# Image 0's keys in two PSUM places instead of one, in a fused linear-attention and convolution kernel

**Trace summary.** How to read it: one execution, slowest core, us unless ns; L and a number is a source line. 1 busy time by engine, 2 the same in 40 slices (tenths; PEclk the granted TensorE clock), 3 DMA queues, 4 the chain that set the end, 5 groups by cost and what they waited for, 6 DMA issues and landing times.

```text
span 1632.6 us, 25426 instructions
## 1 busy us (share of the span) xinstructions
PE 1589.8 (97%) x8860; PEld 1325.1 (81%) x8860; DVE 1503.4 (92%) x2230; ACT 1139.7 (70%) x1768; POOL 84.9 (5%) x92
## 2 busy tenths in 40 slices
PE   8887999999999999999999999999999999999998
PEld 7666888888888888888888888888888888888665
DVE  5767799998999999999999989999899999999997
ACT  3455777777888788877888778887787656664432
POOL 2000000100001000010000000010000100000000
PEclk9998999999999999999999999999999999999999
DMA  9976489777889779887888869887788866875686
GB/s 332 318 260 223 144 289 286 250 260 225 297 277 288 228 262 296 261 277 234 263 287 279 277 204 304 274 269 260 222 299 253 249 190 208 248 204 171 205 240 157
DMA packets 87148, 411.13 MB, mean 252 GB/s; under 512 B 9712, under 2 KB 14064, under 8 KB 62704
## 3 DMA queue, kind: packets, MB, share of 16 engines
q1 hardware_dynamic: 77376, 343.25, 58.4%
q0 software_dynamic: 9072, 66.06, 20.2%
q10 hardware_dynamic: 576, 0.20, 0.0%
HBM read 275.25 MB, written 133.17 MB: 250 GB/s over the span
## 4 chain that ended last, share of the span: by engine, by line
PE 77%; DVE 16%; issue 5%; DMA 1%; ACT 1%; DVEq 0%; ACTq 0%
PE conv_ps L641 13%; PE conv_ps L643 13%; PE conv_ps L642 13%; PE gram_ps L748 10%; PE gram_ps L776 6%; PE wide_ps L725 5%; PE wide_ps L641 3%; PE wide_ps L642 3%; PE conv_ps L696 3%; PE wide_ps L643 3%; DVE win_lo L1298 2%; DVE x_parts L1155 2%; PE gram_ps L781 1%; PE wide_ps L714 1%; DMA x_pair<-in_x 1%
## 5 line engine op out<-in xcount | busy, mean ns | idle before, releaser
L641 PE MATMUL conv_ps<-win_hi,wc_hi 128*128 128x512 f32 x1104 | 464.0, 420 | 0.0
L643 PE MATMUL conv_ps<-win_hi,wc_lo 128*128 128x512 f32 x1104 | 440.2, 399 | 0.0
L642 PE MATMUL conv_ps<-win_lo,wc_hi 128*128 128x512 f32 x1104 | 440.1, 399 | 0.0
L921 ACT ACTIVATE et<-wide_ps 128x512 f32<-128x512 f32 x256 | 152.0, 594 | 195.3 <-PE wide_ps L725 194.8
L748 PEld LDWEIGHTS gram_ps<-xt,et 128*128 128x128 f32 x2048 | 248.3, 192 | 15.0 <-issue 4.2
L748 PE MATMUL gram_ps<-xt,et 128*128 128x129 f32 x2048 | 251.8, 275 | 2.6 <-issue 1.6
L643 PEld LDWEIGHTS conv_ps<-win_hi,wc_lo 128*128 128x128 f32 x1104 | 207.8, 188 | 52.5
L642 PEld LDWEIGHTS conv_ps<-win_lo,wc_hi 128*128 128x128 f32 x1104 | 208.9, 189 | 41.6 <-issue 1.9
L641 PEld LDWEIGHTS conv_ps<-win_hi,wc_hi 128*128 128x128 f32 x1104 | 208.2, 189 | 42.3 <-issue 1.9
L953 ACT ACTIVATE win_hi<-points 128x1024 fp32r<-128x1024 f32 x184 | 195.1, 1060 | 60.3 <-DVE points L1293 46.0
L1298 DVE TENSOR_TENSOR win_lo<-points,win_hi 128x1024 fp32r<-128x1024 f32 x184 | 224.3, 1219 | 3.7 <-ACT win_hi L953 3.7
(11 more groups left out here) (191 smaller groups left out, 2309.3 us busy)
## 6 DMA issues: line engine op xcount, KB each, us to landing
xt<-in_x_turned SPq DMA_DIRECT2D x128, 516.0 KB, 3.8
x_ring<-in_x SPq DMA_DIRECT2D x128, 512.0 KB, 7.9
out<-far_sum SPq DMA_DIRECT2D x63, 1024.0 KB, 6.2
out<-stage POOLq DMA_DIRECT2D x63, 1024.0 KB, 11.8
x_pair<-in_x SPq DMA_DIRECT2D x114, 512.0 KB, 7.4
x_tile<-in_x SPq DMA_DIRECT2D x48, 1152.0 KB, 5.5
x_tile<-in_x SPq DMA_DIRECT2D x16, 1088.0 KB, 5.1
x_tile<-in_x SPq DMA_DIRECT2D x4, 512.0 KB, 12.0
```

The costliest lines, as they stand in the source:

```text
L641: pe.matmul(ps_out, w_hi, m_hi, start=start, stop=False)
L642: pe.matmul(ps_out, w_hi, m_lo, start=False, stop=False)
L643: return pe.matmul(ps_out, w_lo, m_hi, start=False, stop=stop)
L921: act.activation(et[:, s % 2, h, :, :], et_banks[h].rearrange("n (s c) -> n s c", c=CH), ACT.Identity).then_inc(et_ready, 1)
```

**Timings so far.**

| | before |
|---|---|
| median of three runs | 1635.42 us |
| the runs | 1633.93 to 1635.6 us |
| profiled execution, its own time | 1634.44 us |
| profiled execution, span | 1632.6 us |
| PE busy | 1589.8 us (97%) |
| DVE busy | 1503.4 us (92%) |
| ACT busy | 1139.7 us (70%) |
| chain that ended last, PE | 77% |

**Task.**

```python
k = softmax(k, axis=-1)                          # over the 16384 pixels
context = einsum('bhdn,bhen->bhde', k, v)
out = einsum('bhde,bhdn->bhen', context, q)
...
x = x + attention(group_norm(x))                 # 1x1 projections, 4 heads of 32
x = x + conv3x3(group_norm(x))
```

**Change tried.** The keys of image 0 get two places: those of even blocks stay in the first two banks of `wide_ps`, those of odd blocks lie in the first two banks of `conv_ps`. The keys of block s then wait for the exponential of block s - 2 rather than s - 1; those of block 1 wait until the head's sum has been copied out of `conv_ps`, and that copy (`add_cov` 0, 0) moves to the front of the list. From block 16 on the keys have one place, as before.

```diff
--- before.py
+++ after.py
@@ -156,13 +156,13 @@
 
 def first_step_events():
 
-    out = [("load_turned", 2), ("load_tile", 0), ("load_tile", 1), ("load_turned", 0), ("load_turned", 1)]
+    out = [("load_turned", 2), ("load_tile", 0), ("load_tile", 1), ("load_turned", 0), ("load_turned", 1), ("add_cov", 0, 0)]
     pending = iter(range(BLOCKS))
     for b in range(BLOCKS):
         out += {12: [("mean", 1), ("deviation", 1)], 13: [("variance", 1), ("eps", 1)]}.get(b, [])
         out += [("key", b + 1), ("turn", b, 0)] if b else [("turn", b, 0), ("key", b + 1)]
         out += [("max", b + 1), ("evict", b, 0), ("exp", b + 1)]
-        out += [("gram", b - 1), ("add_gram", b - 1)] if b else [("add_cov", 0, 0)]
+        out += [("gram", b - 1), ("add_gram", b - 1)] if b else []
         out += [("scale_key", 1)] if b == 14 else []
         out += [("moments", 1)] if b == 11 else []
         out += [("split_low", b - 1)] if b > HEAD_BLOCKS else []
@@ -381,7 +381,8 @@
         conv_ps = ps("conv_ps", [CH, CONV_BANKS, HALF])
         wide_ps = ps("wide_ps", [CH, 4, HALF])
         gram_ps = ps("gram_ps", [CH, HALF])
-        key_ps = wide_ps[:, 0:2, :].rearrange("c h n -> c (h n)")
+
+        key_places = [b[:, 0:2, :].rearrange("c h n -> c (h n)") for b in (wide_ps, conv_ps)]
         et_banks = (wide_ps[:, 2, :], wide_ps[:, 3, :])
 
 
@@ -499,6 +500,9 @@
 
             return groups_until(q) + sum(1 for group in groups_of(q) if group[-1] < max(b, HEAD_BLOCKS if q == 0 else 0))
 
+        def key_place(s):
+            return key_places[s % 2 if s < BLOCKS else 0]
+
         def rows_of(image, t):
             p, r = divmod(t, TILES)
             return image[p, :, r * TILE_ROWS * WIDTH:(r + 1) * TILE_ROWS * WIDTH]
@@ -703,8 +707,14 @@
             def key(s):
                 if s % BLOCKS == 0:
                     pe.wait_ge(wk_ready, s // BLOCKS + 1)
-                if s:
+                if s > BLOCKS:
                     pe.wait_ge(exp_ready, s)
+                elif s >= 2:
+                    pe.wait_ge(exp_ready, s - 1)
+                elif s:
+
+                    pe.wait_ge(cov_added, 1)
+                key_ps = key_place(s)
                 pe.wait_ge(ring_loaded[s % RING], 16 * (s // RING + 1))
                 if s >= FIRST_PARTED:
                     pe.wait_ge(key_lo_ready, s - FIRST_PARTED + 1)
@@ -906,7 +916,7 @@
             def exp_block(s):
                 b = s % BLOCKS
                 act.wait_ge(max_ready, s + 1)
-                act.activation(e_block[:, s % 2, :], key_ps, ACT.Exp, bias=neg_max[:, b % 4:b % 4 + 1],
+                act.activation(e_block[:, s % 2, :], key_place(s), ACT.Exp, bias=neg_max[:, b % 4:b % 4 + 1],
                                scale=-1.0).then_inc(exp_ready, 1)
                 if b:
                     act.activation(alpha[:, b % 4:b % 4 + 1], neg_max[:, (b - 1) % 4:(b - 1) % 4 + 1], ACT.Exp,
@@ -1136,7 +1146,7 @@
                 if s:
                     dve.wait_ge(max_ready, s)
                 dve.wait_ge(key_done, s + 1)
-                dve.tensor_scalar(e_block[:, s % 2, :], key_ps, 1.0, neg_max[:, before:before + 1],
+                dve.tensor_scalar(e_block[:, s % 2, :], key_place(s), 1.0, neg_max[:, before:before + 1],
                                   ALU.mult, ALU.min, accum_out=neg_max[:, b % 4:b % 4 + 1]).then_inc(max_ready, 1)
 
             def add_gram(s):
```

**Estimate beforehand.** In image 0's stretch, transfers were taken as the floor and 9.3 us of waits as the ceiling. Two terms, 2 + 2 = 4 us off 1635.4, gave an expected 1631.3 us, range 1627.3 to 1634.6.

**Outcome.**

| | before | after |
|---|---|---|
| median | 1634.08 us (10 runs) | 1629.28 us (10 runs) |
| lowest to highest | 1631.92 to 1635.6 us | 1626.93 to 1631.31 us |
| profiled execution, its own time | 1634.44 us | 1626.93 us |
| profiled execution, span | 1632.6 us | 1625.1 us |

A forecast was written before the change was run, and what follows sets the result against it.

The forecast's parts named there:

- First term: Image 0, at 89.27 us: 1.98 us of keys leave the path between exponential and turn; gain of about 2 us should stay.
- Second term: Image 0, 40 to 60 us: DMA engines 0.85 busy, so at most about 3 us to gain, of which 2 taken.
- Transfers are the floor in between: Image 0's other TensorE visits lie between transfers; DMA engines 0.96 busy from 60 to 80 us, so little left there.
- The 9.3 us of waits for the exponential as ceiling: In seven blocks of image 0 keys wait for the exponential, 9.3 us in all; claimed as the most to gain.
- The danger, a longer stretch at half clock after image 0: 140 to 160 us: shifted order lengthens half clock, costing 5 to 6 us, ending about 1637 us; slower given 0.05.

**Why the prediction was right, and where it was not.**

The change made the kernel 4.8 us faster (1634.08 to 1629.28 us, ratio 0.9971, 0.9963 to 0.9980). The main cause is the wait that it removes: the keys of a block no longer wait until the exponential has emptied the place of the block before. With the second place and the moved copy kept and only that wait put back, the kernel took 1634.69 us against 1635.0 us for the kernel before (ratio 0.9999, 0.9990 to 1.0008): the gain was gone.

**The size.** Forecast were 4.1 us off 1635.4, as two terms of 2 us; measured were 4.8 us.

**First term: one key block leaves the path where transfers are no longer awaited (2 us).** Right, and a little small. With only the keys from block 10 on let ahead the kernel ran 2.9 us faster (0.9982, 0.9973 to 0.9991). On the chain of work, the turn of the block follows its exponential at once (87.42 us after an exponential that starts at 86.25 and takes 1.12), where 1.98 us of keys stood between them before. The forecast that this gain stays also held: the lead in the traces is 1.85 us where the last awaited load has landed, 3.61 us at that block's Gram product and 4.28 us where the Gram matrix of image 0 is turned (128.70 us rather than 132.98). The last 0.7 us were not foreseen, as no duration was to change: behind that block the Gram products follow 4.38 us apart instead of 4.6, and TensorE's weight loads for the keys, which had waited for the exponential 11 times, wait for none.

**Second term: 2 of at most 3 us from the slack of the DMA engines between 40 and 60 us.** The size held, the account of it was too coarse. The lead arises at the very start, in blocks 1 to 3, and in the same way as the first term: one key block, that of block 2, leaves the path behind an exponential, here ahead of the first awaited loads. The first Gram product starts 2.33 us earlier, of which some 1.8 us are this key block and 0.57 us the clock of the two profiled executions. VectorE is then through with its statistics earlier, and the loads of image 1 that wait for these statistics go out at 49.51 rather than 51.78 us. With only blocks 1 to 3 let ahead the kernel ran 2.5 us faster (0.9985, 0.9976 to 0.9994). The mean DMA share from 40 to 60 us, from which the term was sized, hardly moved (0.85 to 0.84), so it was luck that it gave the right size. That the earlier issue of these loads carries the lead on is the likely way, but it is not shown step by step: between the two traces the lead at later loads goes from 2.6 us down to 0.26 and back to 2.47.

**Transfers are the floor in between.** Right in the main. With only blocks 4 to 9 let ahead nothing was gained (1.0006, 0.9997 to 1.0014), and with the loads of image 1 cut to an eighth the change was worth 8.0 us instead of 4.8 (1630.09 to 1622.07 us). But transfers are not all of it: with only blocks 4 to 9 let ahead, the chain lies on VectorE's own work from 51 to 61.6 us, and on loads and the statistics behind them only after that.

**The 9.3 us of waits for the exponential as ceiling.** This step was wrong, though the forecast time did not lean on it. These waits mostly moved: the turns now wait 6.7 us for the same exponentials. And with the loads cut to an eighth, the change gained 8.0 us (9.2 us at the turn of the Gram matrix in the traces) in a kernel whose keys waited 6.7 us for exponentials, so such a sum is no ceiling. The one place held up two engines in turn: VectorE also waited 9.0 us for keys in that kernel, and 3.4 us once the keys had two places. The bound to use is TensorE's work, about 4.4 us a block, which that kernel then reached.

**The danger, a longer stretch at half clock after image 0.** It did not come: the mean granted clock from 140 to 160 us is 0.74 in both profiles. What was not foreseen is half clock inside image 0, though a mean clock of 0.92 from 40 to 60 us showed it. The profiled execution before has such a stretch from 40 to 44 us (0.58) and the one after has none up to 140 us. Such a stretch need not go with the wait: the kernel before with the loads cut has none from 40 to 44 us (1.00; it has one from 44 to 48 us, 0.61), and the changed one with the loads cut has one (0.69).

**The clock as a rival cause.** Every timed run has its mean granted clock: on average 0.991 in the ten runs of the changed kernel and 0.989 in 29 runs of the kernel before. Runs with a higher mean clock are shorter, whatever the kernel, so part of the difference goes with the clock. At the same mean clock the changed kernel is still faster: at 0.988 it took 1631.2 and 1631.3 us against 1635.6 to 1636.7 us, at 0.991 1629.1 and 1629.4 us against 1631.5 to 1633.1 us. With one straight line through all runs of this case, 0.76 us for 0.001 of mean clock, the change is worth about 4.0 us at equal clock, give or take 0.8; blocks 1 to 3 alone come to 1.8 us and those from block 10 on to 2.6 us, each give or take 0.7. These are estimates from the runs' times and clocks. Whether the change itself raises the mean clock a little stays open.

The Trainium skill's page Perfetto Trace Analysis, section Matmuls, says that independent groups of matmuls should go round several PSUM banks, so that one is emptied by the other engines while the next is filled. The traces agree: the keys of block 2 fill their place at 41.78 us while VectorE reads those of block 1 from 41.63 to 42.91 us. In this kernel it paid 2.5 and 2.9 us where the wait for the filled place was on the chain of work, and nothing measurable in the blocks between, where loads and VectorE's work were.

The Trainium skill's page DMA: Bandwidth & Descriptors, section Where 436 GB/s comes from, gives about 358 GB/s as what binds a core's loads from HBM. The rates while loads are awaited, 344 and 345 GB/s from 60 to 100 us after the change, lie near it; but from 36 to 40 us the same core moved 412 GB/s, so here the measurement decides, and that figure was not the limit.

**What to carry to other kernels.**

A second buffer is worth what it takes from the chain, stretch by stretch: look at what ends the wait of the engine behind the buffer, and where that is a load or another engine's work, count nothing but the head start ahead of the first such piece. Do not take the sum of one engine's waits for what can be won: the waits may only move to the next instruction, and a buffer that two engines share holds up both. To test where a gain arises, let the relaxed wait act in one range of the loop at a time; here three ranges gave 2.5, 0 and 2.9 us for a whole of 4.8, each to within about 1.5 us. When the gain is a few parts in a thousand, compare runs of the same mean clock too.

**What the runs showed of the hardware.**

The half-clock stretches inside image 0 moved from trace to trace. In five of the eight there is one near 39 to 43 us, with a mean granted clock from 40 to 44 us of 0.58 in the kernel before, 0.59 with the wait put back, and 0.61, 0.69 and 0.70 in three others. Others lie further on, as from 54 to 60 us (0.72) and 84 to 94 us (0.83) with only blocks 1 to 3 let ahead. From 36 to 140 us the changed kernel has none. Each of these stretches comes behind a wait of TensorE of 1.85 to 2.59 us, but not each such wait brings one: the changed kernel has waits of 2.59 us up to 39.13 and 2.32 us up to 65.44, and with only blocks 4 to 9 let ahead the keys behind a wait of 3.01 us, at 88.94, still took 1.98 us.

With part or all of them at half clock, a block's keys took 2.6 to 3.4 us instead of 1.9 to 2.0. One such stretch can thus cost a quarter or more of the 4.8 us that were studied here. A landmark in one trace could not tell the parts apart, and ten or so timed runs of each kernel could.
